# A graph network's last normalisation, moved inside its second edge pass

**Profile.** How to read it: one execution, slowest core, us unless ns; L and a number is a source line. 1 busy time by engine, 2 the same in 40 slices (tenths; PEclk the granted TensorE clock), 3 DMA queues, 4 the chain that set the end, 5 groups by cost and what they waited for, 6 DMA issues and landing times. The chain is left out here.

```text
span 1559.7 us, 24004 instructions
## 1 busy us (share of the span) xinstructions
PE 1036.3 (66%) x5378; PEld 767.1 (49%) x5378; DVE 1274.6 (82%) x3713; ACT 925.9 (59%) x2037; POOL 921.7 (59%) x693
## 2 busy tenths in 40 slices
PE   3667678888888820233332888899999986656661
PEld 2444456666656510122221566688887754434441
DVE  2999999999999869899997344566667659999998
ACT  8777777777777720488885333333322216777777
POOL 5887777677766000354443778788786416566653
PEclk9898998998999965555555899999999998788776
DMA  4443354444544147465655444555555502444443
GB/s 103 102 104 93 100 129 121 114 128 128 137 134 135 51 135 214 103 155 149 154 148 142 122 108 104 143 145 144 144 165 151 156 18 69 119 114 112 114 119 92
DMA packets 266387, 191.88 MB, mean 123 GB/s; under 512 B 44664, under 2 KB 252649, under 8 KB 266249
## 3 DMA queue, kind: packets, MB, share of 16 engines
q1 hardware_dynamic: 227849, 159.08, 38.1%
q0 software_dynamic: 38400, 31.28, 8.4%
HBM read 158.84 MB, written 30.90 MB: 122 GB/s over the span
## 5 line engine op out<-in xcount | busy, mean ns | idle before, releaser
L521 POOL DMA_INDIRECT arena<-in_x,idx_all x240 | 360.6, 1503 | 140.1 <-issue 76.4
L521 POOL DMA_INDIRECT arena<-x_scratch,idx_all x240 | 294.6, 1227 | 102.0 <-issue 83.1
L623 PE MATMUL psum<-arena 128*128 128x125 f32 x1776 | 220.7, 277 | 0.2 <-DMA arena<-in_x 0.2
L564 POOL TENSOR_TENSOR arena<-arena 128x600 f32<-128x600 f32 x50 | 72.4, 1449 | 236.5 <-ACT arena L900 236.5
L623 PEld LDWEIGHTS psum<-arena 128*128 128x128 f32 x1776 | 210.4, 194 | 0.8 <-issue 0.8
L681 PE MATMUL psum<-arena 125*128 125x256 f32 (+2 forms) x480 | 134.7, 427 | 112.5 <-ACT arena L811 97.6
L715 PE MATMUL psum<-ident,arena 128*120 128x128 f32 x250 | 66.1, 430 | 214.6 <-POOL arena L564 214.6
L1217 DVE TENSOR_SCALAR arena<-iota_f,rel_col,gate 125x256 f32<-125x256 f32 (+2 forms) x240 | 95.1, 462 | 133.6 <-ACT gate L937 128.7
L715 PEld LDWEIGHTS psum<-ident,arena 128*120 128x120 f32 x250 | 45.8, 213 | 235.1 <-POOL arena L564 213.2
L681 PEld LDWEIGHTS psum<-arena 125*128 125x128 f32 x480 | 85.5, 213 | 145.3 <-ACT arena L811 107.2
L932 ACT ACTIVATE arena<-psum,cols 128x500 f32<-128x500 f32 x60 | 40.6, 677 | 187.1 <-PE psum L737 187.1
(11 more groups left out here) (119 smaller groups left out, 2654.3 us busy)
## 6 DMA issues: line engine op xcount, KB each, us to landing
arena<-rel_scratch SPq DMA_DIRECT2D x120, 125.0 KB, 3.5
arena<-in_node_vec SPq DMA_DIRECT2D x50, 300.0 KB, 3.5
arena<-in_x SPq DMA_DIRECT2D x50, 300.0 KB, 4.0
x_scratch<-arena SPq DMA_DIRECT2D x50, 300.0 KB, 3.2
arena<-x_scratch SPq DMA_DIRECT2D x50, 300.0 KB, 3.9
out<-arena SPq DMA_DIRECT2D x50, 300.0 KB, 3.1
arena<-in_x SPq DMA_DIRECT2D x100, 128.0 KB
arena<-x_scratch SPq DMA_DIRECT2D x100, 128.0 KB
```

Source lines behind the costliest of these rows:

```text
L521: pool.indirect_dma_start(out=rows[u][0:ROWS, t, :], out_offset=None, in_=table, in_offset=bass.IndirectOffsetOnAxis(ap=idx_all[0:ROWS, k, ...
L623: mm = pe.matmul(banks[1][:, t * ROWS:(t + 1) * ROWS], L["windows"][v][:, (t * B + w) * D:(t * B + w + 1) * D], L["onehots"][v][:, at:at + ...
```

**Old kernel.**

| | us |
|---|---|
| median of 3 runs (lowest, highest) | 1560.77 (1560.16, 1566.74) |
| profiled execution: own time | 1562.33 |
| profiled execution: span | 1559.7 |
| busy: TensorE matmul | 1036.3 (66%) |
| busy: VectorE | 1274.6 (82%) |
| busy: ScalarE | 925.9 (59%) |
| busy: GpSimd | 921.7 (59%) |

**Reference program.**

```python
dst = (30000 * uniform ** 2).astype(int32)        # sorted
edge_feat = concatenate([x[src], x[tgt]], axis=1)
h = relu(edge_feat @ W1 + b1)
w = sigmoid(h @ W2 + b2)[:, 0]
agg = segment_sum(w[:, None] * x[src], tgt, num_segments=N)
attended = x + agg
mu, var = mean(attended, -1), mean(square(attended - mu), -1)
x1 = (attended - mu) * rsqrt(var + EPS) * gamma + beta     # L1_gnn_ref
out = layernorm(x + x1)
```

**Modification.** The last stage becomes a second set of stages, "node", in the same list of steps as the edge stages, on 60 chunks of 500 nodes. `released` says after how many edge chunks a node chunk is final for targets spread as the square of a uniform number (the program tests that on the device first, and otherwise takes its wide path). The mean is taken out on TensorE by a centering matrix, the first variance comes from squares on ScalarE, roots and gates are made with Ln and Exp. The sums of four tiles are packed one behind the other over banks 3 to 5 (before: a bank for each tile, 4 to 7), so that banks 6 and 7 are free for the node rows; behind the edges all eight are used in turn. A step of TensorE begins with the sums of chunk s - 3 (before: ended with them), a step of VectorE with their adds. The second pass has two slots for maps and windows (before: three). In the first pass the sums are packed over banks 5 to 7, with three row slots (before: four).

```diff
-STORE_LAG = 8
+NODE_SLOTS = 3
+MID_SLOTS = 2
+LOAD_AHEAD = 3
+STORE_LAG = 3
-ROW_SLOTS0 = 4
+ROW_SLOTS0 = 3
-HELD_BANKS = 3
+HELD_BANK = 5
+SUM_BANK = 3
+ATT_BANK = 6
+MAP_SLOTS1 = 2
+DRAIN = 4
+def released(c, chunks):
+    return min(chunks, 1 + math.ceil(math.sqrt(chunks * (c + 1))))
+def node_steps(chunks):
+    at, steps = -1, {}
+    for c in range(chunks):
+        at = max(at + 1, released(c, chunks) + DRAIN - 1)
+        steps[at] = c
+    return steps
+def interleaved(chunks, nodes, *stages):
+    for s in range(0, max(nodes) + STORE_LAG + 1):
+        for of, lag, fn in stages:
+            k = s - lag if of == "edge" else nodes.get(s - lag, -1)
+            if 0 <= k < chunks:
+                fn(k, k % ESLOTS, k // ESLOTS)
+def bank_pieces(tile, bank):
+    at, end = bank * 512 + tile % TPC * blocks(tile // TPC) * P, 0
+    n = blocks(tile // TPC) * P
+    cuts = [0] + [c for c in range(P, n, P) if (at + c) % 512 == 0] + [n]
+    return at, n, list(zip(cuts, cuts[1:]))
...
             def sum_rows(k, u, i):
 
-                B = blocks(k)
+                if k:
+                    pe.wait_ge(added, TPC * k)
                 for t in range(TPC):
-                    pe.wait_ge(picked, k * TPC + t + 1)
-                    if later(k, 1):
-                        pe.wait_ge(added, (k - 1) * TPC + t + 1)
-                    pe.matmul(banks[4 + t][:, 0:B * P], rows1[k % ROW_SLOTS][0:ROWS, t, :], pick1[(k * TPC + t) % PICKS][:, 0:B * P],
-                              start=True, stop=True).then_inc(summed, 1)
+                    tile = k * TPC + t
+                    at, _, pieces = bank_pieces(tile, SUM_BANK)
+                    pe.wait_ge(picked, tile + 1)
+                    for a, b in pieces:
+                        mm = pe.matmul(psum[:, at + a:at + b], rows1[k % ROW_SLOTS][0:ROWS, t, :], pick1[tile % PICKS][:, a:b], start=True, stop=True)
+                    mm.then_inc(summed, 1)
+            def attend(place, before, c, u, i):
+                pe.wait_ge(x1_loaded[u], loads_done(i))
+                if before[c] >= 0:
+                    pe.wait_ge(n2["t"], before[c] + 1)
+                bank = banks[place[c]]
+                pe.matmul(bank[0:ROWS, 0:TPC * D], ident[0:ROWS, 0:ROWS], fx[u].rearrange("p j f -> p (j f)"), start=True, stop=False)
+                for j in range(TPC):
+                    mm = pe.matmul(bank[0:ROWS, j * D:(j + 1) * D], node_table[:, c * CHUNK + j * ROWS:c * CHUNK + (j + 1) * ROWS], center[:, :],
+                                   start=False, stop=(j == TPC - 1))
+                mm.then_inc(n2["att"], 1)
+            def attend_narrow(c, u, i):
+                pe.wait_ge(added, TPC * released(c, EC))
+                attend(*att_places(EC, NODES_NARROW), c, u, i)
...
             def l1_pe(narrow):
                 if narrow:
-                    straight(EC, ESLOTS, (2, hidden_rows), (1, turn_rows(L1, rows1)), (1, expand(L1)), (2, logit_rows), (3, sum_rows))
-                    pe.wait_ge(added, ET)
+                    interleaved(EC, NODES_NARROW, ("edge", 3, sum_rows), ("edge", 2, hidden_rows), ("edge", 1, turn_rows(L1, rows1)),
+                                ("edge", 1, expand(L1)), ("node", 0, attend_narrow), ("edge", 2, logit_rows))
...
# ScalarE
-                act.activation(gate1[0:ROWS, u, :], banks[3][0:ROWS, 0:TPC], ACT.Sigmoid, bias=b2_col[0:ROWS, :]).then_inc(L1["weight"], 1)
+                act.activation(gate1[0:ROWS, u, :], banks[2][0:ROWS, CHUNK:CHUNK + TPC], ACT.Exp, bias=nb2_col[0:ROWS, :], scale=-1.0).then_inc(L1["weight"], 1)
+            def square_rows(bank, c, u, i):
+                act.wait_ge(n2["att"], c + 1)
+                if c >= NODE_SLOTS:
+                    act.wait_ge(n2["rsA"], c - NODE_SLOTS + 1)
+                if c >= MID_SLOTS:
+                    act.wait_ge(n2["out"], c - MID_SLOTS + 1)
+                for j in range(TPC):
+                    last = act.activation(ft[c % MID_SLOTS][:, j, :], bank[0:ROWS, j * D:(j + 1) * D], ACT.Square, accum_out=ssqA[:, u, j:j + 1])
+                last.then_inc(n2["squared"], 1)
...
             def l1_act(narrow):
                 if narrow:
-                    straight(EC, ESLOTS, (2, relu_rows), (1, copy_in(L1, xsT1, xdT1, L1["product"], True)), (2, sigmoid_rows))
+                    interleaved(EC, NODES_NARROW, ("edge", 2, relu_rows), ("node", 2, inverse_b), ("edge", 1, copy_in(L1, xsT1, xdT1, L1["product"], True)),
+                                ("edge", 2, sigmoid_rows), ("node", 2, norm_out), ("node", 0, squares(NODES_NARROW)), ("node", 0, inverse_a))
...
# VectorE
+            def add_one(k, u, i):
+                dve.wait_ge(L1["weight"], k + 1)
+                dve.tensor_scalar(gate1[0:ROWS, u, :], gate1[0:ROWS, u, :], 1.0, None, ALU.add).then_inc(gate_step, 1)
+            def invert(k, u, i):
+                dve.wait_ge(gate_step, 2 * k + 1)
+                dve.reciprocal(gate1[0:ROWS, u, :], gate1[0:ROWS, u, :]).then_inc(gate_step, 1)
             def pick_rows(k, u, i):
-                dve.wait_ge(L1["weight"], k + 1)
+                dve.wait_ge(gate_step, 2 * k + 2)
...
+            def stats_b(c, u, i):
+                dve.wait_ge(n2["s"], c + 1)
+                for j in range(TPC):
+                    last = dve.bn_stats(stB[:, u, j, :], ft[c % MID_SLOTS][:, j, :])
+                last.then_inc(n2["stB"], 1)
+            def moments_b(c, u, i):
+                dve.wait_ge(n2["stB"], c + 1)
+                for j in range(TPC):
+                    last = dve.bn_aggr(mvB[:, u, j, :], stB[:, u, j, :])
+                last.then_inc(n2["mvB"], 1)
...
             def l1_dve(narrow):
                 if narrow:
                     dve.wait_ge(cols_zeroed, NCH)
-                    straight(EC, ESLOTS, (0, make_onehot(L1)), (2, pick_rows), (3, add_sums))
+                    interleaved(EC, NODES_NARROW, ("edge", 3, add_sums), ("edge", 0, make_onehot(L1)), ("node", 1, scale_gamma(NODES_NARROW)), ("node", 2, shift_b),
+                                ("node", 1, add_xb), ("edge", 2, add_one), ("node", 1, stats_b), ("edge", 2, invert), ("node", 1, moments_b),
+                                ("edge", 2, pick_rows))
```

More of the change, by code:

```diff
@@ L20 @@
+import math
 from contextlib import ExitStack
@@ L107, in blocks, with att_places @@
     return 1 + (k >= TWO_BLOCKS_FROM) + (k >= THREE_BLOCKS_FROM)
[L110 to L119, removed]
+def released(c, chunks):
[6 more added lines that the diff above has]
+    return steps
+def att_places(chunks, nodes):
+    place, before = {}, {}
+    last = {}
+    for s in sorted(nodes):
+        c = nodes[s]
+        place[c] = ATT_BANK + c % 2 if s < chunks + DRAIN else c % 8
+        before[c] = last.get(place[c], -1)
+        last[place[c]] = c
+    return place, before
+def interleaved(chunks, nodes, *stages):
[9 more added lines that the diff above has]
+    return at, n, list(zip(cuts, cuts[1:]))
 def loads_done(i):
@@ L138, in gnn_two_layers @@
     assert PER_PART == HALVES * ROWS and WINDOW <= 512
+    NODES_NARROW, NODES_WIDE = node_steps(EC), {EC + DRAIN + c: c for c in range(EC)}
     assert HALVES * ROWS * 2 == CHUNK and NCH % NSLOTS == 0 and PER_PART * NPART == N
@@ L172, in node_cols @@
             return node_table[:, bass.ds(c * NC + at, n)]
[L174 removed]
+        ARENA = 19232
         arena = sb("arena", [P, ARENA])
@@ L260, in gnn_two_layers @@
         xsT1, xdT1, hid1 = V1[0:3]
[L261 to L264, removed]
+        V1 = V1[3:]
+        onehot1 = V1[0:MAP_SLOTS1]
+        V1 = V1[MAP_SLOTS1:]
+        rel_t1 = [v.bitcast(REL) for v in V1[0:ESLOTS]]
+        window1 = V1[ESLOTS:ESLOTS + MAP_SLOTS1]
+        pick1 = [v[0:ROWS] for v in V1[ESLOTS + MAP_SLOTS1:ESLOTS + MAP_SLOTS1 + PICKS]]
         gate1 = sb("gate1", [P, ESLOTS, TPC])
@@ L342, in gnn_two_layers @@
         rows_stored = sems("rows_stored", NSLOTS)
-        n2 = {s: sem("n2_" + s) for s in ("xb", "t", "t_rest", "s", "stA", "mvA", "sdA", "rsA", "mbA", "normA", "stB", "mvB", "sdB", "rsB", "mbB", "normB", "normB_rest")}
+        x1_loaded, out_stored = sems("x1_loaded", NODE_SLOTS), sems("out_stored", NODE_SLOTS)
+        n2 = {s: sem("n2_" + s) for s in ("xb", "att", "squared", "logA", "rsA", "logB", "t", "s", "stB", "mvB", "rsB", "mbB", "out")}
+        center_ready = sem("center_ready")
+        gate_step = sem("gate_step")
         @block.sync
@@ L452, in _, with x1_load, out_store @@
                 sp.wait_ge(rows_stored[u], 16 * (NCH // NSLOTS))
+            def x1_load(c, u, i):
+                if c >= NODE_SLOTS:
+                    sp.wait_ge(n2["att"], c - NODE_SLOTS + 1)
+                    sp.wait_ge(n2["xb"], c - NODE_SLOTS + 1)
+                sp.dma_start(fx[u], x1_dram[c * CHUNK:(c + 1) * CHUNK, :].rearrange("(j p) f -> p j f", p=ROWS)).then_inc(x1_loaded[u], 16)
+            def out_store(c, u, i):
+                sp.wait_ge(n2["out"], c + 1)
```

(128 more changed lines are left out.)

119 lines of the change are left out of this document (55 added, 64 removed).

**Outcome.** Slower: a run takes 5.0% more time than it did.

| | before | after |
|---|---|---|
| median (lowest, highest), us | 1562.02 (1560.16, 1566.74) | 1642.79 (1628.05, 1649.14) |
| span of the profiled execution, us | 1559.7 | 1644.2 |
| busy: TensorE / VectorE, us | 1036.3 / 1274.6 | 1093.7 / 1204.3 |

The kernel became slower: after is 1.050 of before, 95% interval 1.042 to 1.058. The first pass and the middle stages hardly moved: the first gather of the second pass starts at 853.64 us before and at 850.51 us after.

What follows compares the result with a forecast made beforehand. The prediction took the chain from logits through gate and picks to sums, with TensorE idle meanwhile, to bound full steps. Start 10, one-block 190, two-block 275, three-block 164 and last steps 120 gave 759 us against 705: 1612 us, range 1565 to 1650.

Steps and rivals of the forecast that it cites:

- The first pass: First edge pass, whose buffers shrink: its time was left unchanged in the forecast.
- The chain from logits to sums: Second pass: gate, node statistics (1.1 us), moments (about 0.6) and picks precede the sums; TensorE idles about 2.6 us per full step.
- TensorE's speed behind the wait: Second pass, two-block steps: TensorE needs about 8.4 us of work, 11 us with its idle time.
- The work behind the edges: After the second pass: 20 steps at 6 us each, ScalarE and VectorE alternating over two buffers, 120 us.
- two- and three-block steps: Second pass: 25 two-block steps at 11 us, 275 us; 13 three-block steps at about 12.6 us, 164 us.
- in the rest: Second pass: start 10 us, and 25 one-block steps, six with nodes, 190 us.
- The way to the other side: Second pass: node work fits VectorE's idle time, TensorE paces at 8.4 and 10 us, near 1490 us; chance of faster 0.22.

**Why the prediction was right, and what was mis-sized.**

The prediction was 1612 us, slower, with a range of 1565 to 1650; measured were 1642.79 us, against 1562.02 before. The prediction's own sum, 759 us behind the 855 us that the change leaves alone, gives 1614 us. The first pass, which it left unchanged although its buffers shrink, did stay as it was: the second pass begins at 850.5 us for 853.6.

**The main cause.** The change put the sums of a chunk at the head of TensorE's step and their adds at the head of VectorE's. With both put back behind the rest, and all else of the change kept, the kernel took 1465.8 us: 177 us less than the change and 95 us less than the kernel before. So the order, with the lower clock behind its waits, is the whole loss and more; moving the last stage into the edge pass is worth having.

**The chain from logits to sums: right.** The prediction said that TensorE would stand idle behind the logits while gate, node statistics and picks are made, about 2.6 us in a full step. The trace shows a wait of 2.18 us (statistics and moments took 0.86 and 0.38 us, not 1.1 and 0.6), and 3.11 us from the start of the logits to the sums where it had been 0.80. That the statistics lengthen it was right too: with the picks ahead of statistics and moments the kernel took 1588.9 us, 54 us less. The order by itself, in the kernel before and without node work, cost 49 us (1610.1 us) by a wait of 0.81 us.

**The step that was mis-sized: TensorE's speed behind the wait.** The prediction took its work at the full clock, 8.4 us, so 11 us for two-block steps. Over the two-block steps the granted clock was 0.83. In a slow step the eight sum matmuls behind the 2.18 us wait took 3.75 us instead of 1.97 and the hidden rows after them were slow too, 3.07 us more in all; over the 25 steps the sums took 3.15 us in the mean. These steps took 314 us, not 275. With the wait in them filled by useless matmuls the clock was 1.00, the sums took 1.97 us again, the 25 steps 273 us, close to the forecast, and the kernel 1607.6 us, 35 us less than the change. That a less busy TensorE goes with a lower clock stood in the rows of before: 0.78 in the last stage, where TensorE was busy for 164 of 285 us, and 1.00 in the pass, where it was full.

**The work behind the edges: too dear.** The prediction gave 20 steps at 6 us, 120 us. They ran at 4.73 us, 99 us from 1545 us to the end, for ScalarE and VectorE did not simply take turns: ScalarE waited for VectorE for only 0.84 us of a chunk. This and the clock go against each other: 39 us and 10 us (two- and three-block steps) too little, 21 us too much, and 2 us too little in the rest make the 30 us between the forecast's sum, 1614 us, and the trace's span, 1644.2 us. That the time fell inside the range is in part luck: without these 21 us it would have been about 1664 us, above 1650.

**What the prediction did not see.** The two halves of the order belong together. With TensorE's half alone put back the kernel took 1579.9 us, only 63 of the 177 us: adds at the head of VectorE's step then wait for the sums at the end of TensorE's, the shift of the node rows stands behind them, ScalarE's output waits 5.54 us for the shift, and the relu that the next logits need stands behind that output. That loop is 11.1 us long.

**The way to the other side was real.** The prediction named 1490 us for a chain that is hidden behind other work. The order that hides it gave 1465.8 us, with two-block steps of 9.31 us, 1.1 us above what TensorE needs (8.23 us where it is never idle), and three-block steps of 10.0 us.

**Still open.** The share of the clock in each one-block step was not taken apart. Why the clock fell behind some waits of about 2.2 us and not behind others is not shown. The kernel with VectorE's adds last but TensorE's sums first was not run, so the 177 us are not divided further between the two halves; nor was one with the node statistics ahead of the gate's first step, where VectorE stood idle for 3.09 us.

**What to carry to other kernels.**

When engines run lists in order, draw each step's chain from engine to engine and ask what the engine that waits has to do meanwhile. The stage that closes the loop (here the sums) belongs behind independent work, one step of slack from its input, and the stage on the other engine that takes up its result moves with it; putting the oldest work first looks natural and puts the newest result on the path. And moving extra work into a pass needs a look at its place in the chain, not only at idle shares: statistics and moments of 0.86 and 0.38 us a step between gate and picks cost 54 us more than the same work behind the picks.

**What the runs showed of the hardware.**

A wait of TensorE can cost more than its length. Behind waits that were mostly about 2.2 us the sums of the change took 3.75 us for 1.97, nearly half rate, in ten of 25 two-block steps, and kept the full rate in four; the granted clock of these steps was 0.83, so that TensorE ran part of the time at the lower of its two levels, 1.2 GHz. Behind waits of 0.81 us in the kernel before with the other order, and of 0.70 us with the rest of the wait filled by useless matmuls, they ran at the full 2.4 GHz, with a clock of 1.00 from 1100 to 1300 us. In the steps of the same kernel that were not filled it was 0.87. The Trainium skill, TensorE: Matmul & The Clock Gate, section "The HAM clock gate", says that the low clock is the default and that activity releases it; these runs agree, down to useless activity that made a kernel 35 us faster.
